# A decoder layer: Q's and K's parts loaded once, with GpSimd making the second copies, and the attention's output stored once and split in the projection

**Profile.** One profiled execution on the slowest core, in us unless ns is written; L12 is line 12 of the kernel. 1 busy time (PEld: TensorE's weight loads), 2 busy tenths in 40 slices (PEclk: granted clock), 3 DMA queues, 4 the chain that ended last, 5 costly groups with the idle time before them and its releaser, 6 DMA issues. The chain is left out here.

```text
span 3087.2 us, 56829 instructions
## 1 busy us (share of the span) xinstructions
PE 2971.3 (96%) x20474; PEld 2222.6 (72%) x20474; DVE 2296.3 (74%) x5308; ACT 2126.5 (69%) x4016; POOL 500.7 (16%) x536
## 2 busy tenths in 40 slices
PE   7999999998888899899999999999999999999998
PEld 6887788766556577677777777777777777777765
DVE  6444534288989543788888988889888888888756
ACT  2111111188989410599999999999999999999865
POOL 1220121021100000112121212121212121212012
PEclk9999999999999999999999999999999999999999
DMA  5444343499999688512121213121212121212051
GB/s 181 129 135 146 103 144 109 120 215 235 223 221 219 202 250 249 137 35 69 35 69 35 69 35 100 35 69 35 69 35 69 35 69 35 69 35 58 23 145 76
DMA packets 334789, 333.79 MB, mean 108 GB/s; under 512 B 17904, under 2 KB 251568, under 8 KB 334128
## 3 DMA queue, kind: packets, MB, share of 16 engines
q1 hardware_dynamic: 334512, 330.15, 40.2%
HBM read 229.42 MB, written 100.66 MB: 107 GB/s over the span
## 5 line engine op out<-in xcount | busy, mean ns | idle before, releaser
L1273 PE MATMUL d_T<-feed_ident,d_prob 128*128 128x128 f32 x6144 | 839.1, 273 | 1.0 <-ACT d_PT L1377 0.4
L1366 ACT ACTIVATE d_prob<-d_prob,dsmall_nmax 128x1608 f32<-128x1608 f32 x512 | 836.3, 1633 | 0.7 <-DVE dsmall_nmax L1433 0.7
L1273 PEld LDWEIGHTS d_T<-feed_ident,d_prob 128*128 128x128 f32 x6144 | 733.6, 141 | 56.8 <-issue 12.1
L1377 ACT ACTIVATE d_PT<-d_T 128x512 f32<-128x512 f32 x1024 | 596.6, 595 | 149.5 <-PE d_T L1273 148.6
L1433 DVE CUSTOM_DVE_ANT_0 d_prob<-d_SC,cross_mask 128x804 f32<-128x804 f32 x512 | 509.0, 994 | 173.5 <-PE d_SC L1256 172.0
L1433 DVE CUSTOM_DVE_ANT_0 d_prob<-d_SC,cross_mask,dsmall_nmax 128x804 f32<-128x804 f32 x512 | 535.8, 1047 | 0.2 <-PE d_SC L1256 0.2
L1295 PE MATMUL ffn_O<-d_PT,near_V 128*32 128x512 f32 x3072 | 408.7, 604 | 0.0
L741 ACT ACTIVATE b_prob<-b_prob,b_nmax 128x128 f32<-128x128 f32 (+3 forms) x512 | 284.0, 556 | 128.3 <-DVE b_nmax L795 127.9
L1444 DVE COPY d_PT<-d_T 128x512 f32<-128x512 f32 x512 | 351.3, 686 | 4.8 <-PE d_T L1273 4.8
L1256 PE MATMUL d_SC<-cross_K,feed_Q 128*128 128x402 f32 x1024 | 322.1, 396 | 7.2 <-DVE dsmall_nmax L1433 4.0
L1256 PE MATMUL d_SC<-cross_K,qs_Q 128*128 128x402 f32 x1024 | 319.5, 393 | 0.0
(11 more groups left out here) (195 smaller groups left out, 4230.2 us busy)
## 6 DMA issues: line engine op xcount, KB each, us to landing
cross_kraw<-in_ctxT SPq DMA_DIRECT2D x128, 201.0 KB, 3.8
a_wraw<-in_wqkvT SPq DMA_DIRECT2D x48, 512.0 KB, 5.9
qk_hi<-a_st_hi SPq DMA_DIRECT2D x64, 256.0 KB, 2.4
qk_lo<-a_st_lo SPq DMA_DIRECT2D x64, 256.0 KB, 2.3
a_x<-in_x SPq DMA_DIRECT2D x16, 512.0 KB, 4.4
v_dram<-a_vst SPq DMA_DIRECT2D x32, 256.0 KB, 2.4
feed_Q<-qk_hi SPq DMA_DIRECT2D x32, 256.0 KB, 5.2
feed_Q<-qk_lo SPq DMA_DIRECT2D x32, 256.0 KB, 6.5
```

The source lines that it names most:

```text
L1273: last = nc.tensor.transpose(T[:, b, c * P:(c + 1) * P], prob[:, n % RING, (4 * g + c) * P:(4 * g + c + 1) * P], ident[:, :])
L1366: nc.scalar.activation(prob[:, n % RING, :], prob[:, n % RING, :], ACT.Exp, bias=nmax[:, s, 1, n:n + 1], scale=-1.0, accum_out=rsum[:, s, ...
L1377: nc.scalar.activation(PT[:, qt % 2, 4 * g:4 * g + 4, j * P:(j + 1) * P], T[:, slot_of(use), :].rearrange("p (c t) -> p c t", t=P), ACT.Co ...
```

**Timings so far.**

| | us |
|---|---|
| median of 3 runs (lowest to highest) | 3085.87 (3084.09 to 3086.06) |
| the profiled execution's own time | 3088.98 |
| its span in the profile | 3087.2 |
| busy in the span: PE, DVE, ACT, POOL | 2971.3, 2296.3, 2126.5, 500.7 |
| stage b's score products, first to last start | 599.9 to 1035.7 |

**Task.**

```python
def attn(x, wq, wk, wv, wo):
    q, k, v = (proj(w) for w in (wq, wk, wv))          # 32 heads of 32
    q, k = rope(q), rope(k)
    scores = einsum('bnth,bnsh->bnts', q, k) / sqrt(32)
    attn = softmax(where(causal, scores, -inf))
    out = einsum('bnts,bnsh->bnth', attn, v)           # to (4, 512, 1024)
    return einsum('btc,dc->btd', out, wo)
x = x + attn(layernorm(x), wq, wk, wv, wo)
x = x + cross_attn(layernorm(x), ctx, ctx, mask)
x = x + ffn(layernorm(x), ...)
```

**Modification.** Each part of Q and K is loaded once per pass: Q's hi and lo parts to rows 0 to 63, K's too. GpSimd copies Q's 64 rows to the lower half in one step, and K's two parts, exchanged, in two more; the scores wait for the last of these. So the tiles hold hi, lo, hi, lo for Q and hi, lo, lo, hi for K. GpSimd's spreading of the inverse row sums comes behind the copies for the next pass. The attention's output is stored once, unsplit; stage c loads it once, and ACT and DVE split it there (GpSimd splits the first 128 tokens during stage b). Further, stage c takes its mask and first keys in several smaller loads between the tiles, puts the transposes of a tile between the two halves of the next one's product, and starts DVE's moments after the first half.

```diff
 def load_heads(sp, feed, it, Q, K, qk_hi, qk_lo):
-    for buf, kq, order in ((Q, 0, (qk_hi, qk_hi, qk_lo, qk_lo)), (K, 1, (qk_hi, qk_lo, qk_hi, qk_lo))):
-        for r, src in enumerate(order):
+    for buf, kq, done in ((Q, 0, feed.bq_in), (K, 1, feed.b_in)):
+        for r, src in enumerate((qk_hi, qk_lo)):
             sp.dma_start(buf[32 * r:32 * r + 32, :, :].bitcast(F32),
                          src[kq * B * C + it * P:kq * B * C + (it + 1) * P, :]
-                         .rearrange("(j p) t -> p j t", p=D)).then_inc(feed.b_in[it % 2], 16)
+                         .rearrange("(j p) t -> p j t", p=D)).then_inc(done[it % 2], 16)
...
-    ao = k.sb("ao", [P, S])
-    aoh = k.sb("aoh", [P, 2, S], F32R)
-    aol = k.sb("aol", [P, 2, S], F32R)
+    ao = k.sb("ao", [P, 2, S])
...
         def store(it, s):
-            for ready, buf, dst in ((aoh_ready, aoh, ao_hi), (aol_ready, aol, ao_lo)):
-                sp.wait_ge(ready, it + 1)
-                sp.dma_start(dst[bass.ds(it * P, P), :], buf[:, s, :].bitcast(F32)).then_inc(out_q[s], 16)
+            sp.wait_ge(ao_ready, it + 1)
+            sp.dma_start(ao_d[it * P:(it + 1) * P, :], ao[:, s, :]).then_inc(out_q[s], 16)
...
+        def twice(it, s):
+            pool.wait_ge(feed.bq_in[s], (it // 2 + 1) * 32)
+
+            wait(pool, rexp_ready, it - 2)
+            wait(pool, feed.out_lo, min(it - 1, len(PIECES)))
+            wait(pool, feed.a_lo, min(it - 1 - FIRST_AT, FIRST_PARTS))
+            nc.gpsimd.tensor_copy(Q[s][P // 2:P, :, :], Q[s][0:P // 2, :, :].bitcast(F32)).then_inc(feed.twice, 1)
+            pool.wait_ge(feed.twice, 3 * it + 1)
+            pool.wait_ge(feed.b_in[s], (it // 2 + 1) * 32)
+            for r in range(2):
+                nc.gpsimd.tensor_copy(K[s][P // 2 + D * r:P // 2 + D * r + D, :, :],
+                                      K[s][D - D * r:2 * D - D * r, :, :].bitcast(F32)).then_inc(feed.twice, 1)
+                pool.wait_ge(feed.twice, 3 * it + 2 + r)
...
+
+        def split_first(n):
+            rows = slice(n * CC // FIRST_PARTS, (n + 1) * CC // FIRST_PARTS)
+            pool.wait_ge(feed.a_in[0], 16)
+            nc.gpsimd.tensor_copy(feed.AH0[:, rows, :], feed.raw[0][:, rows, :]).then_inc(feed.a_hi, 1)
+            pool.wait_ge(feed.a_hi, n + 1)
+            nc.gpsimd.tensor_tensor(out=feed.AL0[:, rows, :], in0=feed.raw[0][:, rows, :],
+                                    in1=feed.AH0[:, rows, :].bitcast(F32), op=ALU.subtract).then_inc(feed.a_lo, 1)
+
+        def body(it, s):
+            if it < last_it:
+                twice(it + 1, 1 - s)
+            if it:
+                inverses(it - 1, 1 - s)
             if it < len(PIECES):
                 split_piece(it)
+            if FIRST_AT <= it < FIRST_AT + FIRST_PARTS:
+                split_first(it - FIRST_AT)
 
...
+        twice(0, 0)
         every(pool, body, last_it)
+        inverses(last_it, last_it % 2)
...
-                pe.wait_ge(in_q[s], (turn(it, s) + 1) * 16 * NLOAD)
+                pe.wait_ge(feed.twice, 3 * it + 3)
...
-        def copy_out(it):
+        def copy_out(it, s):
             act.wait_ge(pv_done, it + 1)
 
-            wait(act, aol_ready, it)
-            nc.scalar.activation(ao[:, :], O[:, :], ACT.Copy).then_inc(osb_ready, 1)
-
-        def split(it, s):
-            act.wait_ge(ao_ready, it + 1)
-
-            wait(act, out_q[s], turn(it, s) * 32)
-            nc.scalar.activation(aoh[:, s, :], ao[:, :], ACT.Copy).then_inc(aoh_ready, 1)
+            wait(act, out_q[s], turn(it, s) * 16)
+            nc.scalar.activation(ao[:, s, :], O[:, :], ACT.Copy).then_inc(osb_ready, 1)
 
...
-        def scale(it):
+        def scale(it, s):
             dve.wait_ge(osb_ready, it + 1)
             dve.wait_ge(rb_ready, it + 1)
-            nc.vector.tensor_tensor(out=ao[:, :], in0=O[:, :], in1=ao[:, :], op=ALU.mult).then_inc(ao_ready, 1)
-
-        def split(it, s):
-            dve.wait_ge(aoh_ready, it + 1)
-            nc.vector.tensor_tensor(out=aol[:, s, :], in0=ao[:, :], in1=aoh[:, s, :].bitcast(F32),
-                                    op=ALU.subtract).then_inc(aol_ready, 1)
+            nc.vector.tensor_tensor(out=ao[:, s, :], in0=O[:, :], in1=ao[:, s, :], op=ALU.mult).then_inc(ao_ready, 1)
 
         def behind(it, n, s):
...
+        def high_a(n):
+            act.wait_ge(feed.a_in[n % 2], (n // 2 + 1) * 16)
+
+            wait(act, mm_done, 2 * n - 2)
+            nc.scalar.activation(AH[n % 2][:, :, :], feed.raw[n % 2][:, :, :], ACT.Copy).then_inc(feed.a_hi, 1)
...
+        def low_a(n):
+            dve.wait_ge(feed.a_hi, FIRST_PARTS + n)
+            nc.vector.tensor_tensor(out=AL[n % 2][:, :, :], in0=feed.raw[n % 2][:, :, :],
+                                    in1=AH[n % 2][:, :, :].bitcast(F32), op=ALU.subtract).then_inc(feed.a_lo, 1)
...
         before_c.last_values()
         pe.wait_ge(feed.out_lo, 2 * CC)
-        project(0, 0, (0,))
-        before_c.last_spread()
-        project(0, 0, (1,))
-        for qt in range(1, QT):
-            project(0, qt)
-            rows_t(0, qt - 1)
-        for b in range(1, B):
-            for qt in range(QT):
-                project(b, qt)
-                rows_t(b, qt - 1) if qt else rows_t(b - 1, QT - 1)
-        end.rows = lambda: rows_t(B - 1, QT - 1)
+        for n in range(NT):
+            project(n, 0)
+            rows_t(n - 1) if n else before_c.last_spread()
+            project(n, 1)
+        end.rows = lambda: rows_t(NT - 1)
...
-        def load_a(sp, n, high, low):
+        def load_a(sp, n):
             b, qt = n // QT, n % QT
-            for src, dst in ((ao_hi, high), (ao_lo, low)):
-                sp.dma_start(dst[:, :, :].bitcast(F32), src[b * C:(b + 1) * C, qt * P:(qt + 1) * P]
-                             .rearrange("(c p) t -> p c t", p=P)).then_inc(feed.c_in[qt % 2], 16)
+            sp.dma_start(feed.raw[n % 2][:, :, :], ao[b * C:(b + 1) * C, qt * P:(qt + 1) * P]
+                         .rearrange("(c p) t -> p c t", p=P)).then_inc(feed.a_in[n % 2], 16)
```

More of the change, by code:

```diff
@@ L49 @@
 BANKS = 8
+RAW_AT, EXPO_AT = 130048, 212800
 class Chain:
@@ L109, in __init__ @@
         self.AL0 = k.sb("AL0", [P, CC, P], F32R)
-        (self.ident_in, self.causal_in, self.b_in0, self.b_in1, self.bv_in0, self.bv_in1, self.piece_in0,
-         self.piece_in1, self.out_hi, self.out_lo, self.c_in0, self.c_in1) = semaphores(
-            nc, keep, "feed", "ident_in causal_in b_in0 b_in1 bv_in0 bv_in1 piece_in0 piece_in1 out_hi out_lo c_in0 c_in1")
+        self.raw = [Kit(nc, "even", WEIGHTS_AT + 65536).sb("raw", [P, CC, P]), Kit(nc, "odd", RAW_AT).sb("raw", [P, CC, P])]
+        self.expo = Kit(nc, "feed", EXPO_AT).sb("expo", [P, 1])
+        (self.causal_in, self.b_in0, self.b_in1, self.bv_in0, self.bv_in1, self.piece_in0,
+         self.piece_in1, self.out_hi, self.out_lo, self.c_in0, self.c_in1, self.bq_in0, self.bq_in1, self.twice,
+         self.a_in0, self.a_in1, self.a_hi, self.a_lo, self.expo_ready) = semaphores(
+            nc, keep, "feed", "causal_in b_in0 b_in1 bv_in0 bv_in1 piece_in0 piece_in1 out_hi out_lo c_in0 c_in1 "
+            "bq_in0 bq_in1 twice a_in0 a_in1 a_hi a_lo expo_ready")
+        self.bq_in, self.a_in = [self.bq_in0, self.bq_in1], [self.a_in0, self.a_in1]
         self.b_in, self.bv_in = [self.b_in0, self.b_in1], [self.bv_in0, self.bv_in1]
@@ L201, in stage_a @@
     rstd = k.sb("rstd", [P, 2])
-    expo = k.sb("expo", [P, 1])
+    expo = feed.expo
     XH = k.sb("XH", [P, CC, HTOK], F32R)
@@ L285, in power @@
                                     in1=expo[:, :], op=ALU.pow).then_inc(rstd_ready, 1)
-        pool.memset(expo[:, :], -0.5).then_inc(expo_ready, 1)
-        pool.wait_ge(expo_ready, 1)
+        pool.memset(expo[:, :], -0.5).then_inc(feed.expo_ready, 1)
+        pool.wait_ge(feed.expo_ready, 1)
         power(0)
@@ L529, in stage_b @@
     RING = 8
-    NLOAD = 8
     SC_BANK = [n % 3 for n in range(NB - 1)] + [1]
@@ L629, in body @@
                 for q in out_q:
-                    sp.wait_ge(q, G // 2 * 32)
+                    sp.wait_ge(q, G // 2 * 16)
+                sp.wait_ge(feed.out_lo, len(PIECES))
                 early(sp)
@@ L772, in behind @@
             if n == OUT_AT and inside(it - 1):
-                copy_out(it - 1)
-            if n == SPLIT_HI_AT and inside(it - 2):
-                split(it - 2, s)
+                copy_out(it - 1, 1 - s)
         def body(it, s):
@@ L782, in _ @@
         every(act, body, last_it)
-        for it in (ITS, ITS + 1):
-            for n in range(NB):
-                behind(it, n, it % 2)
+        for n in range(NB):
+            behind(ITS, n, ITS % 2)
     @block.vector
@@ L829, in behind @@
             if n == SCALE_AT and inside(it - 1):
-                scale(it - 1)
-            if n == SPLIT_LO_AT and inside(it - 2):
-                split(it - 2, s)
+                scale(it - 1, 1 - s)
         def body(it, s):
@@ L840, in _ @@
         every(dve, body, last_it)
```

(178 more changed lines are left out.)

50 lines of the change are left out of this document (23 added, 27 removed).

**Predicted.** The prediction took PE, DVE and ACT to bound the attention together, with transfers sometimes last. It summed 20 + 15 + 15 - 3, about 47 us, of 3086, predicting 3040 us, range 3015 to 3070.

**Outcome.** Run time went down by 1.6%.

The changed kernel takes 3035.32 us (median of 4 runs, 3035.02 to 3038.88) where the kernel before, timed beside it, took 3085.97 us. The ratio is 0.9837, with a 95% interval of 0.982 to 0.9854. The profiled execution's span fell from 3087.2 to 3033.3 us.

A forecast was written before the change was run, and what follows sets the result against it.

The forecast's parts named there:

- Transfers in the attention: Attention: with traffic per pass falling from about 2.8 to 1.5 MB, TensorE's wait for K's last part goes, about 20 us.
- The splits: Behind each attention pass: removing them frees DVE 24 and ACT 20 us in 32 passes, of which 15 us counted as gain.
- GpSimd's copies: Attention: three added copies of 2048 elements per partition, at most 2.5 us each, 7.4 us per pass; scores not expected to wait.
- The feared case: Attention: copies at GpSimd's subtraction rate, three taking 19 us, set about 21 us per pass; near 3310 us; slower given 0.08.
- The projection: Output projection: one input instead of two removes 15 us of TensorE's 18.2 us load waits; ACT and DVE take the split.
- The transposes between the halves: Projection: moving the transposes between the product's halves leaves DVE less slack and may give back 3 us.

**Why the prediction was right, and where its sum was not.**

The measured 3035.3 us lies in the forecast range of 3015 to 3070 and near the forecast 3040: 50.6 us gained against 47 forecast. The main cause is transfers. With the second store, the double loads of Q and K and the old splits put back in the attention and GpSimd's copies taken out, the attention took 442.8 us, as before the change (442.5), against 420.9 in the changed kernel. In the projection all 18.2 us of TensorE's waits for loads are gone. But two of the prediction's terms were far off, 15 us too much for the splits and about 15 too little for the projection, and that they cancelled is luck.

- **Transfers in the attention, forecast 20 us: right in size, 21.6.** The forecast took it from TensorE's wait for K's last part, 18.1 us in 400. In the whole attention that wait was 22.7 us, and 6.7 remained, now for GpSimd's copies behind the loads, so the waits gave 16.0. The same products also took 6.3 us less of TensorE's time, at a granted clock of 0.99 instead of 0.97, which the forecast did not count. It thought of the halved Q and K loads first, but the second store weighed more: taking that store out of the kernel with all the old traffic shortened the attention by 15.0 us, from 442.8 to 427.8; going on to half the loads, with the copies in their stead and without the splits, brought 7 more. Other orders were not run.
- **The splits, forecast 15 us: nothing.** The prediction took part of 752 and 617 ns per pass as gained, since three engines were each busy about nine tenths. A pass that waits for no transfer takes 12.74 us with the splits and 12.75 without, while DVE's busy time in such a pass falls from 12.2 to 11.6 us. Put back without GpSimd's copies beside them, the splits left the attention at 427.8 us against 429.7 without them. An engine's busy share close to its neighbours' did not make its work part of the pace.
- **GpSimd's copies, forecast at most 2.5 us each and hidden: right.** They took 1.89 us each. Scores waited 6.7 us for them in all 32 passes, while loading the parts twice without any copies made the attention 8.8 us longer. The feared case, copies at the rate of GpSimd's subtraction, did not come.
- **The projection, forecast 15 us less 3: far too small, 26.6.** Three steps failed. First, the 18.2 us of waits were taken for the whole price; behind them 21 of the 768 products ran at the lower clock, 0.43 instead of 0.23 us apart, about 4 us more, and about 4 us of the gain stay unplaced. Second, the reason given, one input of 512 KB instead of two, was only half of it. With the input loaded twice in the new order the projection stayed at 189.0 us while the DMA engines moved 278 GB/s; with the old late issue and half the volume it took 189.8; with both it took 206.2. In the new kernel either half of the change hides the loads. Most of the waits in that last run, 7.8 of 9.0 us, are the time of the split behind the loads, which the old kernel did not have there. Third, the row read for this term names the residual input, which the change does not halve. In the kernel before, the product waited for it though only DVE's sum reads it; it landed last at all eight waits, and 8.6 of the 18.2 us passed after the other two loads had landed. The changed kernel's product no longer waits for it. No run put that back alone, so how the projection's gain divides between volume, time of issue and this wait stays open.
- **The handover, not in the forecast.** The projection's second tile was loaded behind the last pass's stores, 9 us after the first product, and TensorE stood still for 7.28 us. With that order put back, keys and mask behind it, the projection took 198.8 us; with the late second tile, keys and mask, but the store at its new place, 191.6. Loading the second tile early is not free: the attention, in which the changed kernel loads it, took 420.2 to 421.8 us in the changed kernel and three variants of its projection that keep that load there, and 417.2 and 416.6 in the two that do not. So the old order cost about 6 us net, and the late second tile without the store ahead of it nothing.
- **The transposes between the halves, forecast to give back 3 us: no cost seen.** The changed projection has no wait of TensorE at all.
- **The start of the cross-attention, not in the forecast: 3.9 us.** TensorE's wait there for DVE's last residual sum fell from 3.2 to 0.4 us. All kernels with the new projection show the shorter cross-attention (1653.4 to 1654.5 us against 1658.4). That it comes from adding the first half while the second is multiplied is argued from the code; no run undid it.

**What to carry to other kernels.**

Price an engine's work from a pass that waits for nothing: if a pass of 12.74 us stays at 12.75 when DVE has half a microsecond less to do, DVE does not set the pace, however busy it looks. When transfers come last, count everything in their queue ahead of the one that is late, stores of earlier results too, and see when it was issued as well as how large it is; here, in the new projection, an earlier issue or half the volume was each enough. Look also at what a semaphore counts: the old product waited for a load that it does not read. A wait of TensorE can be dearer than its length: behind the 7.28 us here nine products ran at half speed. And count an early load where it is issued as well as where it is used.

**What the runs showed of the hardware that was not expected.**

GpSimd's copies were free for DVE only because the change also took away DVE's one operation of the pass with two inputs in SBUF. With that subtraction put back beside the copies, nine of 31 stretched from 0.69 us to between 1.77 and 2.43, and the attention grew by 10.3 us; without the copies the same subtraction cost nothing. DVE's copies out of PSUM kept their durations (689 ns with the copies beside them and 689 before). This is the exclusive port pair that the Trainium skill's page "SBUF — State Buffer" describes in its section "SBUF: two separate sides".

A GpSimd copy of 2048 elements per partition took 1.89 us for 32 rows and for 64 rows alike, so Q's copy in one step of 64 rows cost half as much per row as K's two steps of 32.
